# A recurrent attention layer: the scan's decays in SBUF instead of PSUM

### Which function is being tuned?

```python
r, k, v = x5[:, :, 3] @ Wr.T, x5[:, :, 0] @ Wk.T, x5[:, :, 2] @ Wv.T      # each (b, l, H, S)
w = jnp.exp(-jnp.exp(time_decay + jnp.tanh(x5[:, :, 1] @ decay_w1) @ decay_w2))
def step(s, rkvw):
    r_t, k_t, v_t, w_t = rkvw
    a = k_t[:, :, :, None] * v_t[:, :, None, :]
    out = jnp.einsum('bhk,bhkd->bhd', r_t, u * a + s)
    return (a + w_t[:, :, :, None] * s, out)
```

### Which lines change?

The decays go to the second half of the slot `pp[:, 0]` in SBUF, beside `kvodd`, and the scan reads them there. ScalarE's copy no longer waits for the contributions to be read from PSUM, but for the last scores of the batch, whose operands lay in `pp`.

```diff
         kvodd = pp[:, 0, 0:1024].rearrange("p (d c n) -> p d c n", d=S, c=C)
+        decays = pp[:, 0, 1024:2048]
...
             def b_decays(b, par, n):
                 act.wait_ge(s_["step_ready"], 4 * b + 4)
-                act.wait_ge(s_["kvhalf_ready"], T * b + T)
-                if last(b):
-                    act.wait_ge(kvx_ready, T)
-                nc.scalar.copy(BB.rearrange("p (d k) -> p d k", d=S),
+                act.wait_ge(s_["score_ready"], ND * (b + 1))
+                nc.scalar.copy(decays.rearrange("p (d k) -> p d k", d=S),
                                spread(dsh[:, :, :].rearrange("p c n -> p (c n)").unsqueeze(1), 1, S)
                                ).then_inc(s_["decays_ready"], 1)
...
                 flat = kvs[:, :, :, :].rearrange("p d c n -> p (d c n)")
-                nc.vector.tensor_tensor_scan(flat, BB, flat, 0.0, ALU.mult, ALU.add).then_inc(s_["scan_ready"], 1)
+                nc.vector.tensor_tensor_scan(flat, decays, flat, 0.0, ALU.mult, ALU.add).then_inc(s_["scan_ready"], 1)
```

### What does the profiler show before the change?

The page is one execution under the profiler, slowest core; times in us unless marked ns, Lnnn a source line. Parts: engine busy times, 40 slices in busy tenths (PEclk is TensorE's granted clock), DMA queues, the critical chain, the costliest instruction groups (busy, mean ns, idle before and its releaser), DMA issues.

```text
span 788.0 us, 17668 instructions
## 1 busy us (share of the span) xinstructions
PE 707.5 (90%) x7412; PEld 494.0 (63%) x7412; DVE 497.5 (63%) x767; ACT 326.8 (41%) x639; POOL 376.0 (48%) x223
## 2 busy tenths in 40 slices
PE   4986799998999989998999979998899979998797
PEld 3763686566674666656774766746765566755673
DVE  5638865695557765597556946587636964489441
ACT  2240844248341763428432483327433384325211
POOL 1148335664458445583357644584356733673000
PEclk9897899999999999999999999999999999999699
DMA  7910001010020201010010200202010000200000
GB/s 207 380 28 27 9 2 43 12 55 10 1 54 1 62 2 35 22 51 13 2 52 3 62 2 1 54 2 62 2 43 12 28 8 2 53 2 28 2 1 27
DMA packets 19275, 28.79 MB, mean 37 GB/s; under 512 B 5888, under 2 KB 11776, under 8 KB 18176
## 3 DMA queue, kind: packets, MB, share of 16 engines
q1 hardware_dynamic: 19200, 27.67, 11.3%
HBM read 18.35 MB, written 4.19 MB: 29 GB/s over the span
## 4 chain that ended last, share of the span: by engine, by line
PE 58%; POOL 16%; issue 15%; DVE 7%; ACT 4%; DMA 0%; POOLq 0%; DVEq 0%; ACTq 0%
PE FB L562 20%; PE BAB L819 7%; POOL pp L487 7%; PE FA L837 5%; PE FB L570 5%; PE BAB L796 3%; PE FA L871 3%; POOL mixes L452 2%; PE FA L638 2%; POOL mixes L450 2%; PE BAB L554 2%; PE FA L858 2%; PE BAB L732 2%; POOL mixes L441 1%; POOL acc L503 1%
## 5 line engine op out<-in xcount | busy, mean ns | idle before, releaser
L487 POOL TENSOR_TENSOR pp<-rT,kT 128x2048 f32<-128x2048 f32 (+1 forms) x32 | 108.7, 3407 | 51.6 <-DVE rT L1230 51.6
L450 POOL TENSOR_TENSOR mixes<-mixes 128x1024 f32<-128x1024 f32 x30 | 71.1, 2369 | 121.4 <-ACT mixes L970 121.4
L452 POOL TENSOR_TENSOR mixes<-mixes,xnT 128x1024 f32<-128x1024 f32 x30 | 71.8, 2393 | 2.3
L562 PE MATMUL FB<-mixes,wk_s 128*128 128x256 f32 x256 | 68.7, 428 | 4.5 <-POOL mixes L452 4.5
L1322 DVE TENSOR_REDUCE half<-half 128x256 f32<-128x2048 f32 (+2 forms) x32 | 64.5, 2016 | 0.6
L503 POOL TENSOR_TENSOR acc<-acc,half 128x512 f32<-128x512 f32 x32 | 41.1, 1284 | 49.5 <-DVE half L1322 48.4
L562 PEld LDWEIGHTS FB<-mixes,wk_s 128*128 128x128 f32 x256 | 54.0, 216 | 15.7 <-POOL mixes L452 3.8
L562 PE MATMUL FB<-mixes,wg_s 128*128 128x256 f32 x256 | 62.1, 392 | 0.0
L970 ACT ACTIVATE mixes<-FA,cols_s 128x256 f32<-128x256 f32 x116 | 45.4, 480 | 37.7 <-PE FA L638 32.7
L562 PE MATMUL FB<-mixes,wv_s 128*128 128x256 f32 x256 | 60.6, 381 | 0.0
L562 PEld LDWEIGHTS FB<-mixes,wg_s 128*128 128x128 f32 x256 | 48.8, 196 | 18.4 <-issue 12.6
(11 more groups left out here) (160 smaller groups left out, 1322.6 us busy)
## 6 DMA issues: line engine op xcount, KB each, us to landing
pp<-x SPq DMA_DIRECT2D x8, 512.0 KB, 3.9
xt<-x SPq DMA_DIRECT2D x8, 512.0 KB, 3.7
vp<-vT SPq DMA_DIRECT2D x128, 32.0 KB, 1.9
out<-wide SPq DMA_DIRECT2D x7, 512.0 KB, 3.0
wv_s<-wv SPq DMA_DIRECT2D x1, 1024.0 KB, 5.0
wk_s<-wk SPq DMA_DIRECT2D x1, 1024.0 KB, 7.2
wr_s<-wr SPq DMA_DIRECT2D x1, 1024.0 KB, 8.3
wg_s<-wg SPq DMA_DIRECT2D x1, 1024.0 KB, 10.3
```

The costliest lines, as they stand in the source:

```text
L450: nc.gpsimd.tensor_tensor(slot, slot, sx, ALU.mult).then_inc(s_["mixm_ready"], 1)
L452: nc.gpsimd.tensor_tensor(slot, slot, xnT[:, :, 1:L + 1], ALU.add).then_inc(s_["mix_ready"], 1)
L487: ins = nc.gpsimd.tensor_tensor(pp[:, i % 2, 0:size].rearrange("p (n i j) -> p n i j", i=m, j=m), spread(r.unsqueeze(3), 3, m), spread(k.u ...
L562: ins = nc.tensor.matmul(dst[:, c * L:(c + 1) * L], weight[:, q, c * P:(c + 1) * P], src[:, q, :], start=(q == 0), stop=(q == C - 1))
```

### How fast was the old version?

| | before |
|---|---|
| time, median of 3 runs | 790.53 us |
| profiled execution: its time / its span | 789.79 us / 788.0 us |
| mean granted clock of TensorE | 0.962 |
| TensorE matmul, busy | 707.5 us (90%) |
| VectorE, busy | 497.5 us (63%) |
| GpSimd, busy | 376.0 us (48%) |
| ScalarE, busy | 326.8 us (41%) |

### Faster or slower?

Change in run time: +0.84%.

| | before | after |
|---|---|---|
| time, median of 7 runs | 789.79 us | 797.38 us |
| lowest to highest | 787.76 to 794.91 us | 796.20 to 799.40 us |
| ratio, 95% interval | | 1.0084 (1.0059 to 1.0108) |
| profiled span | 788.0 us | 793.8 us |
| VectorE, busy | 497.5 us | 513.6 us |

What follows compares the result with a forecast made beforehand. The scan, ahead of the states TensorE's last products need, was taken to be held by GpSimd: 6 x 1.0 + 0.8 = 6.8 us, less 0.1 us a batch, about +6 us, 796.5 us, range 789.0 to 804.5.

Steps and rivals of the forecast that it cites:

- within 1% of before: Whole kernel's time: chance 0.52, against 0.06 for faster by over 1% and 0.42 for slower by over 1%.
- The relaxed wait: ScalarE's copy of the decays: gives almost nothing, as the scan follows the addition ending at 368.15, not the copy.
- 0.1 us a batch: Wait removed by the change: 0.1 us a batch taken off the forecast loss of 6.8 us.
- The scan would last about 4.3 us in six batches: VectorE's scan, batches 1 to 6: held by GpSimd's addition from 368.19 to 370.19, about 4.3 us in place of 2.29.
- GpSimd, waiting already, would be served ahead of VectorE's next instruction: GpSimd's addition beside the scan: runs before VectorE's next instruction, so GpSimd's time, 2.97 us, stays unchanged.
- Half of the 2.0 us would be lost per batch: Batches 1 to 6: between losing nothing and 2.0 us longer, half taken, 6 x 1.0 us.
- a pause of TensorE that either falls into the new wait or comes again: TensorE's last state products: 1.91 us pause falls into the wait, nothing lost, or comes behind it, batch 2.0 us longer.
- Batch 0 would lose 0.8 us: First batch's scan: held some 0.8 us, added to the loss of the six batches.
- The last batch would lose nothing: Last batch's scan: not held, so no loss there.
- The rival: VectorE's slow 2.29 us scan doesn't contend with GpSimd; only the shorter wait is left, 789.7 us; no separate chance given.

### Why was the prediction right?

The main cause of the measured outcome: with the decays in SBUF the scan has two large SBUF operands, and so it waits for the GpSimd addition that runs beside it. Six of the eight scans take 4.15 us in place of 2.29, and the kernel 797.38 us in place of 789.79. Two experiments hold it between them. With the operands left as before and only the scan's start held back until GpSimd was done, the kernel took 798.46 us, with scans of 2.29 us. With the decays in SBUF but the other operand read from PSUM, which leaves the chunks' summed contributions out of the scan, it took 789.09 us, again with scans of 2.29 us. In a third kernel, with both operands in SBUF and GpSimd held back until the scan was done, the scans took 2.29 us as well. The prediction said 796.5 us (789.0 to 804.5), within 1% of before as the likeliest case.

Point by point:

- The relaxed wait is worth almost nothing, since the scan waits for the kv addition and not for the copy: the runs bear it out. With the old waits put back the copy started about 0.4 us later in relation to the addition and still ended before it in all but the last batch, where the scan waited 0.15 us, and the time was 799.27 us, ratio 1.0113 (1.0050 to 1.0176), not told apart from the changed kernel's 1.0084. In every batch the scan starts 0.03 to 0.04 us behind the end of the addition, before and after, so the 0.1 us a batch that the forecast took off for the wait doesn't show there. The copy takes 1.14 us into SBUF and took 1.02 into PSUM; in both kernels it ends ahead of the addition in every batch, and delays no scan.
- The scan would last about 4.3 us in six batches: 4.15 us, in exactly those six. It was read from the trace of before, where GpSimd's addition, begun beside VectorE's addition of two SBUF tiles, ended 2.04 us behind it, while the PSUM scan ran on beside GpSimd unhindered.
- GpSimd, waiting already, would be served ahead of VectorE's next instruction, so that TensorE's k projection wouldn't move: GpSimd's addition is 2.97 us before and after, and TensorE follows it 0.05 us later before, 0.06 after.
- This agrees with the Trainium skill, page "SBUF — State Buffer", section "SBUF: two separate sides": the port pair that VectorE and GpSimd share is an exclusive lock for a whole instruction, taken also by a VectorE instruction with two SBUF inputs when the GpSimd instruction reads SBUF. The run with one SBUF operand beside GpSimd (2.29 us) and the run with two and no GpSimd (2.29 us) are the two sides of that rule.
- Half of the 2.0 us would be lost per batch, 1.0 us: this term was mis-sized. Measured at TensorE's first feed-forward matmul of each batch it is 7.88 us over six batches, 1.31 us each. It was 8.54 us, 1.42 each, where only the scan's start was held back, and 9.71 us, 1.62 each, where the old waits stood again. Single batches scatter far more, from 0.70 to 2.36 us in the changed kernel and from -0.02 to 4.66 with the old waits back, though the six scans are equally long in both. The picture behind it, a pause of TensorE that either falls into the new wait or comes again, was too simple. In the batch near 370 us the products ended 3.04 us later in relation to the addition (15.22 us behind its start in place of 12.18), with two pauses, 1.70 and 2.36 us, where there had been one of 1.91. Then 1.68 us came back: from there to the v projection it took 3.49 us in place of 5.17. The windows of TensorE's projections behind the products tell why (stretch, its length, busy us of PE, PEld, DVE, ACT, POOL, granted clock, DMA share, GB/s). Before, then after:

```profile
378.80:380.50 1.70, 1.70 (x10) 1.48 (x8) 0.96 (x2) 1.09 (x2) 1.62 (x2) 0.86 0.00 0
380.50:382.40 1.90, 1.90 (x6) 1.51 (x5) 1.76 (x5) 0.00 (x0) 1.31 (x1) 0.50 0.00 0
382.40:384.20 1.80, 1.80 (x7) 1.45 (x6) 1.56 (x8) 0.00 (x0) 0.00 (x0) 0.71 0.05 9
```

```profile
384.10:387.80 3.70, 3.70 (x22) 3.24 (x18) 2.67 (x9) 1.08 (x2) 1.81 (x1) 1.00 0.02 4
```

  Behind its pause the kernel before was granted 0.50 (1.2 GHz) for part of these matmuls; the changed one was at 1.00 (2.4 GHz) throughout. So in this batch the delay went by how waits, pauses and clock fell together. That the scatter of the other batches has the same cause wasn't shown. An even half of the delay was a guess that came out at two thirds or more.
- Batch 0 would lose 0.8 us: it lost nothing. The clash was there, but on the other side: GpSimd's multiplication started 1.14 us into the scan and took 3.30 us in place of 2.35, and VectorE's two expansions ended 9.89 us behind the scan's start in place of 9.28. TensorE's products didn't end later for it.
- The last batch would lose nothing: it was 0.91 us shorter than before, with shorter pauses of TensorE in its products (the last 1.34 us in place of 1.89). The change isn't shown to be the cause, as the same batch was also 0.64 us shorter with one operand in SBUF, and 0.29 us longer with the old waits back.

These misses nearly cancel in the sum, so that 796.5 us came this close to 797.38 is in part luck; the mechanism and the length of the scans are not. Forecast were 6 us for the six batches, 0.8 for the first and 0.8 off for the shorter wait, 6.0 in all; the traces show 7.9 for the six and 0.9 back in the last, 7.0 in all. (The two spans differ by 5.8 us, since the profiled execution of the changed kernel was already some 1.15 us ahead in its first batch; the medians of 7 runs differ by 7.6. The forecast had started from 790.53 us, the median of 3 runs, where 7 runs gave 789.79, and that hid 0.7 us of the miss.) The rival, that so slow a scan doesn't contend at all, is refuted by the six scans of 4.15 us. What wasn't tried is the gain that the relaxed wait might have with the scan's contention taken away in a kernel that computes everything; the 789.09 us of the run with one SBUF operand (ratio 0.9949 to 0.9999) is a bound for it, 0.5% at the most.

### What carries over to other kernels?

Before an operand of a VectorE instruction moves from PSUM to SBUF, count its SBUF operands and look at what GpSimd does in that stretch: with the second one in SBUF it waited here for a GpSimd instruction that was under way or already waiting, 1.86 us for each of six scans, and that wait was recorded as its own duration and not as idle time. A duration with two values in one line (2291 and 4149 ns) is the sign to look for in the profile. And a delay handed to TensorE need not be worth its own length: here 1.86 us became 1.31 us a batch on average, and single batches of one execution scatter too far to read it from one of them.

### What did the runs show of the hardware?

- In these traces, who waits goes first. GpSimd's addition, waiting for VectorE's addition, ran ahead of the scan, though the scan was released 0.03 us behind VectorE's addition. In the first batch of the changed kernel the same holds the other way round, when GpSimd came during the scan. The timeline:

```profile
91.27 2.29 DVE L1357 TENSOR_TENSOR_SCAN kvs<-pp,kvs 128x1024 f32<-128x1024 f32 x1
92.41 3.30 POOL L451 TENSOR_TENSOR mixes<-mixes 128x1024 f32<-128x1024 f32 x1 [6.80 <-ACT mixes L971]
93.59 7.57 DVE L1365 TENSOR_TENSOR wide<-kvs,cm_s 128x1024 f32<-128x1024 f32 x2
95.79 3.62 POOL L453 TENSOR_TENSOR mixes<-mixes,xnT 128x1024 f32<-128x1024 f32 x1
```

  GpSimd's multiplication ends 2.15 us behind the scan's end (95.71 against 93.56), and VectorE's expansions, two instructions of some 1.9 us each when alone, take 7.57 us for the pair: each waits for one GpSimd instruction. Where GpSimd was made to wait for the scan, VectorE's next instruction got ahead by 0.11 us, and the kernel took 826.58 us.
- The wait isn't for large instructions with two tensors alone. In two batches of the changed kernel a VectorE TENSOR_SCALAR of 64 elements a partition that began 0.03 us behind GpSimd's addition took 2.19 us in place of 0.20, and ended with it. In the kernel before, and in the one with one operand in SBUF, all eight of these instructions took 0.20 us.
- TensorE's pauses without a releaser lie in the products of the states, hundreds of matmuls of some 10 ns. In the changed kernel's batch near 370 us the two pauses are 4 + 64 + 59 = 127 matmuls and as many weight loads apart. The Trainium skill, page "Runtime: NRT & Kernel Launch", section "Instruction fetch mechanics", has instructions fetched in blocks of 16 KiB, 256 instructions, and calls the cost of crossing a block's end mostly hidden. The distance of 254 fits the block; pauses of 1.70 and 2.36 us don't fit a hidden cost. That these pauses are fetches wasn't tested, and why a delayed batch sometimes has a second one stays open.
- The granted clock was lower behind idle time in some batches and not in others. In the kernel where GpSimd waited for the scan, 5.2 us with almost no matmul were followed by a clock of 0.50 (1.2 GHz), and the next 16 matmuls took 6.48 us in place of 3.72. In the changed kernel's batch near 370 us it stayed at 1.00 (2.4 GHz) behind pauses of 1.70 and 2.36 us.
